# A four-layer block with a deformable convolution on 8 cores: half of the second image's transfers issued by ScalarE, and a new order of steps

## The chip, the cores and the metric

The kernel runs on the eight cores of one Trainium2 chip. Each core takes two of the sixteen images and runs the same program on them, without exchange with the others. The metric is the device time of the slowest core, in microseconds (us). A core has five engines that run their own instruction streams side by side: TensorE (PE, matmuls), VectorE (DVE), ScalarE (ACT), GpSimd (POOL) and SyncE (SP); they wait for each other by semaphores. A transfer between DRAM and on-chip memory (a DMA) is issued by an instruction of one engine's queue and carried out by the core's 16 DMA engines.

## The reference

The input is 16 images of 256 channels of 32x32, in float32. Four layers follow each other, each added to its input and each on a group-normalised copy of it:

```
x = x + L0(_gn(x))   # 1x1 convolution, then attention among channels
x = x + L1(_gn(x))   # 3x3 convolution with weights computed from the data
x = x + L2(_gn(x))   # depthwise 3x3 and 1x1 convolution with pruning
x = x + L3(_gn(x))   # deformable convolution (DCNv3), 16 groups of 16 channels
```

Only the fourth layer matters here. Per pixel and group, offsets and a softmax mask for 9 taps are computed from a normalised depthwise convolution. Each tap then reads a projected copy of the image at a fractional place:

```
samp = (v00 * (1 - wx) + v01 * wx) * (1 - wy) + (v10 * (1 - wx) + v11 * wx) * wy
out = einsum('hwpc,hwp->hwc', samp, mask)      # sum over the 9 taps p
result = out @ out_w + out_b
```

## The kernel before, in words

Each core has image 0 and image 1 in its memory throughout. The fourth layer turns the sampling into matmuls: a tap's bilinear weights are written as a row of weights over the neighbourhood of a pixel (up to 4 pixels away), and TensorE multiplies bands of such rows with blocks of the projected image.

The stages of this layer for an image are these. **Hats**: ScalarE (L1617, L1620) makes the triangular weight functions of the offsets. **Rows**: 18 units are built in nine twos, which are called w0 to w8 here. For each two VectorE multiplies hats (L1473) and adds the end diagonals (L1501), TensorE sums over the taps into its accumulators (L912), and ScalarE copies the ends (L1794) and the sums (L1802, called the eviction of the two here) to a slot. There are two slots, the tile `partial` and the tile `om`, which take turns; for image 1 w5 and w7 go to `om`, w6 and w8 to `partial`. Four DMAs (L639, 192 KB each) then write the slot into the DRAM scratch `taps_dram`. **Sampling**: the image's outputs are cut into four quarters. A quarter reads its band of rows back from `taps_dram` in 12 DMAs (L521, eight of 288 KB and four of 96 KB, in two halves b = 0 and 1), and needs its near blocks of the projected image (16 DMAs of 128 KB an image, L581, from `img_dram` into memory that earlier weights leave free, the tiles `wdw`, `weights` and `rows`). TensorE multiplies them in two parts (L940), ScalarE evicts each (L1812), TensorE projects (L954) and adds far points (L955), VectorE adds to the result (L1521), and a DMA stores it (L661). Quarters 0 and 1 need the rows of w0 to w4, quarters 2 and 3 all of them; quarters 0 and 2 need near blocks 1 to 8, quarters 1 and 3 near blocks 9 to 16. Image 1's quarters use the places `band`, `work`, `band` and `hats_spread`; GpSimd blanks `work` (L1927) after VectorE's copy to `mixed` (L1444), and `hats_spread` (L1941) after the eviction of w8.

The waits among these steps are: VectorE builds at most two steps ahead of TensorE's sums; its second step in a two waits for the ends of the two before; TensorE's first step in a two waits for the eviction two before; ScalarE's ends wait until the slot's earlier writes have landed.

Each engine's program is made of streams, one for each stage and image. A table (`ORDER`) says in which order an engine's streams advance by a step: a capital is image 0, a small letter image 1, with F first, N near blocks, L loads, S side (offsets and masks), H hats, P far points, W rows, X sampling. So the order in which an engine runs its work is written out by hand. All DMAs of the stages above are on SyncE's queue, except that ScalarE issues the second half (b = 1) of the loads of quarters 2 and 3 of image 1 (`two_queues`).

## Time and profile before

| | |
|---|---|
| time, median of 3 runs (lowest to highest) | 601.06 us (600.8 to 606.3) |
| the profiled execution: time, span of its slowest core | 607.09 us, 605.3 us |
| spans of the eight cores | 589.3 to 605.3 us |
| busy, of the span: TensorE, VectorE, ScalarE, GpSimd | 440.3 us (73%), 414.6 (68%), 246.3 (41%), 106.3 (18%) |
| the chain that ended last: VectorE, TensorE, issue, ScalarE, SyncE's queue | 35%, 27%, 13%, 12%, 7% |

The shares are means over stages with different limits, so they say little of one stage. In rows of a timeline a row is one instruction or a run of the same ones; SPq and ACTq are the DMA issues of SyncE's and ScalarE's queues, and their duration is that of the issue, not of the transfer. Idle time in brackets is that of the engine just before the row, with the instruction that released it.

### The profile page before, as it was taken

The page shows a single profiled execution, that of the slowest core. Times are in us where ns is not written, and L with a number is a line of the kernel's source. Part 1 is how long each engine was busy: PE and PEld are TensorE (multiplying, and loading weights), DVE is VectorE, ACT ScalarE, POOL GpSimd, SP SyncE. Part 2 cuts the span into 40 slices and gives each one's busy share as a digit, 9 for nine tenths or more (in the row PEclk, how much of TensorE's full clock was granted, in tenths as well). Part 3 has the DMA queues.
Part 4 walks back from the last instruction along what each step waited for, and adds up shares of the span by engine and source line. Part 5 has one row for each costly group of instructions (what it writes and reads, how often), then busy time and mean ns, then how long its engine had stood idle before and what let it go on. Part 6 is the DMA issues. An engine that isn't in the chain of part 4 may idle for free.

```text
span 605.3 us, 9370 instructions; the slowest of 8 cores (589.3 to 605.3 us)
## 1 busy us (share of the span) xinstructions
PE 440.3 (73%) x3874; PEld 228.8 (38%) x3874; DVE 414.6 (68%) x623; ACT 246.3 (41%) x357; POOL 106.3 (18%) x67
## 2 busy tenths in 40 slices
PE   0699878766647688788489973579987869773595
PEld 0266432211122253445255331134655445242474
DVE  2300428999999787379999899998958768942010
ACT  0532342111131553357952764268737546231010
POOL 5100123354414010101010303210210010044000
PEclk9999899987788799799686996898799989987698
DMA  8999940000000000021460354858768596798761
GB/s 250 345 352 349 345 151 1 1 0 0 1 1 2 0 1 0 1 78 62 167 174 20 71 135 108 293 132 210 209 157 228 121 249 140 226 232 224 209 206 48
DMA packets 86876, 83.21 MB, mean 137 GB/s; under 512 B 59312, under 2 KB 68528, under 8 KB 86064
## 3 DMA queue, kind: packets, MB, share of 16 engines
q1 hardware_dynamic: 85152, 79.28, 45.1%
q10 hardware_dynamic: 1296, 2.75, 1.4%
q0 software_dynamic: 384, 0.56, 0.4%
q8 instruction: 31, 0.51, 0.3%
q14 instruction: 13, 0.11, 0.1%
HBM read 35.72 MB, written 46.86 MB: 136 GB/s over the span
## 4 chain that ended last, share of the span: by engine, by line
DVE 35%; PE 27%; issue 13%; ACT 12%; SPq 7%; DMA 3%; POOL 3%; POOLq 0%; DVEq 0%; ACTq 0%
PE ps L696 6%; PE ps L912 5%; DVE hats_spread L1473 5%; PE ps L940 4%; SPq L639 3%; SPq L521 3%; DVE work L1156 3%; PE ps L954 3%; DVE xp_qx L1089 3%; DVE work L1164 3%; PE ps L721 2%; DVE partial L1473 2%; ACT hats_spread L1617 2%; DMA early_weights<-weights_in 2%; DVE om L1473 2%
## 5 line engine op out<-in xcount | busy, mean ns | idle before, releaser
L912 PE MATMUL ps<-hats_spread,cst 64*64 64x384 f32 (+1 forms) x504 | 66.2, 584 | 18.6 <-DVE hats_spread L1473 12.8
L770 PE MATMUL ps<-work,early_weights 64*64 64x512 f32 x288 | 45.6, 734 | 31.3 <-DVE near_samp L1156 12.9
L912 PE MATMUL ps<-partial,cst 64*64 64x384 f32 (+1 forms) x252 | 50.5, 535 | 18.1 <-DVE big L1473 11.2
L912 PEld LDWEIGHTS ps<-hats_spread,cst 64*64 64x64 f32 x504 | 23.8, 152 | 52.5 <-issue 25.1
L1521 DVE SCALAR_TENSOR_TENSOR big<-ps,cols,big 128x256 f32<-128x256 f32 x8 | 3.5, 480 | 56.4 <-PE ps L955 56.4
L1812 ACT ACTIVATE near_samp<-ps 128x512 f32<-128x512 f32 x16 | 9.6, 598 | 75.5 <-PE ps L940 75.5
L954 PE MATMUL ps<-near_samp,wout 128*128 128x256 f32 x128 | 34.5, 417 | 3.5 <-ACT near_samp L1812 3.5
L1473 DVE TENSOR_TENSOR hats_spread<-hats_spread 128x1344 f32<-128x1344 f32 x21 | 32.3, 1551 | 5.3 <-PE ps L912 5.0
L912 PEld LDWEIGHTS ps<-partial,cst 64*64 64x64 f32 x252 | 17.8, 142 | 46.8 <-issue 20.5
L770 PEld LDWEIGHTS ps<-work,early_weights 64*64 64x64 f32 x288 | 9.9, 152 | 64.8 <-DVE near_samp L1156 20.3
L1164 DVE TENSOR_TENSOR work<-work 128x1024 f32<-128x1024 f32 x16 | 33.9, 2117 | 0.5
L1473 DVE TENSOR_TENSOR hats_spread<-xp_qx,hats_spread 128x1344 f32<-128x1344 f32 x21 | 32.1, 1548 | 0.5 <-PE ps L912 0.4
L954 PEld LDWEIGHTS ps<-near_samp,wout 128*128 128x128 f32 x128 | 25.7, 206 | 10.3 <-ACT near_samp L1812 4.2
L912 PE MATMUL ps<-om,cst 64*64 64x448 f32 (+1 forms) x132 | 28.7, 573 | 0.2 <-DVE hats_spread L1473 0.2
L912 PE MATMUL ps<-big,cst 64*64 64x384 f32 (+1 forms) x120 | 25.6, 564 | 0.0
L828 PE MATMUL ps<-weights,work 128*128 128x432 f32 x64 | 24.8, 535 | 0.8 <-ACT work L1765 0.8
L1802 ACT ACTIVATE partial<-ps 128x448 f32<-128x448 f32 x26 | 23.5, 1011 | 2.9 <-PE ps L912 2.8
L1620 ACT ACTIVATE hats_spread<-hats_spread 128x1152 f32<-128x1152 f32 (+2 forms) x18 | 23.8, 1324 | 0.6
L696 PE MATMUL ps<-xp_qx,early_weights 128*128 128x512 f32 x32 | 16.6, 662 | 8.1 <-ACT xp_qx L1656 6.1
L1794 ACT ACTIVATE partial<-hats_spread 64x128 f32<-64x128 f32 x32 | 13.9, 434 | 20.0 <-DVE hats_spread L1501 17.4
L849 PE MATMUL ps<-band,wdw 64*64 64x512 f32 (+1 forms) x144 | 18.4, 662 | 4.7 <-ACT band L1656 4.7
L1473 DVE TENSOR_TENSOR partial<-xp_qx,hats_spread 128x1344 f32<-128x1344 f32 x10 | 15.5, 1552 | 8.2 <-PE ps L912 7.6
(354 smaller groups left out, 984.2 us busy)
## 6 DMA issues: line engine op xcount, KB each, us to landing
taps_dram<-hats_spread SPq DMA_DIRECT2D x13, 1152.0 KB, 17.8
band<-taps_dram SPq DMA_DIRECT2D x44, 288.0 KB
taps_dram<-partial SPq DMA_DIRECT2D x52, 192.0 KB
taps_dram<-om SPq DMA_DIRECT2D x20, 192.0 KB, 4.2
img_dram<-hats_spread SPq DMA_DIRECT2D x2, 1344.0 KB, 25.9
wdw<-img_dram SPq DMA_DIRECT2D x18, 128.0 KB, 3.9
work<-taps_dram SPq DMA_DIRECT2D x8, 288.0 KB
band<-taps_dram SPq DMA_DIRECT2D x22, 96.0 KB
```

Source lines behind the costliest of these rows:

```text
L521: eng.dma_start(to.rearrange("p s g i -> p (s g i)"), cells).then_inc(s_bl[place], 16)
L696: mm = pe.matmul(m.bank(b), w(k), t(k), start=(k == 0), stop=(k == K - 1))
L770: mm = pe.matmul(ps[g * SIDE:(g + 1) * SIDE, 4 + 2 * (i % 2) + h - 4 * f, :], w2x[rows_in, i // TAPS, i % TAPS, g * SIDE:(g + 1) * SIDE], ...
L828: mm = pe.matmul(m.bank(4 + t % 4, OM), m.acc[:, k, t * P:(t + 1) * P], wt("om_w", k), start=(k == 0), stop=(k == K - 1))
L849: mm = pe.matmul(o.rearrange("p (h w) -> p h w", w=W), wdw[rows_in, stage, k, 3 * i + j, :], shifted_in[rows_in, first + i - 1:last + i - ...
L912: mm = pe.matmul(ps[turned(x, a), 4 + a, to], ident[rows_in, rows_in], planes[rows_in, j, source], start=(k == 0 and j == 1), stop=(step = ...
L940: mm = pe.matmul(o, near_of(quarter, pair, turn)[:, g * CG:(g + 1) * CG], band_at(place, pair)[:, :, place_at:place_at + z - a, g, :], sta ...
L954: pe.matmul(o, wout[:, gq, half * P:(half + 1) * P], samp[:, gq, :], start=(gq == 0), stop=False)
L1164: vec.tensor_tensor(o, o, t, ALU.add).then_inc(s_v, 1)
L1473: return build(vec.tensor_tensor(o, hatys[half][:, :, 3 * i:3 * i + 3, :].rearrange("p e j a -> p j e a"), cells, ALU.mult))
L1620: act.activation(flat, flat, ACT.Relu, bias=1.0, scale=-1.0).then_inc(signal, 1)
L1802: act.activation(bass.AP(o.tensor, o.offset + RUN, [list(o.ap[0]), [RUN, D - 2]] + skew), bank(4 + a, (D - 2) * HG).rearrange("p (d i g) - ...
```

## The change

For image 1, half of the row writes (x = 1 of each pair, 18 DMAs), all 16 near blocks and the second half of the band loads of quarters 0 and 1 too (12 DMAs) are issued by ScalarE. Two functions, `near_blocks` and `write_rows`, hold what SyncE's program had in place, and ScalarE has two new streams (`writes`, R, and `near`). The table of orders is another for every engine; the diff shows that of ScalarE alone.

```diff
-STREAMS = {"first": "F", "near": "N", "loads": "L", "side": "S", "hats": "H", "far": "P", "rows": "W", "sample": "X"}
+STREAMS = {"first": "F", "near": "N", "loads": "L", "side": "S", "hats": "H", "writes": "R", "far": "P", "rows": "W", "sample": "X"}
...
     "scalar":
-        "F f F S f S3 s S s3 S2 s2 S s S L s S4 s5 S7 s S2 s S3 s2 S s S2 s S2 s2 S2 s5 S H3 s2 H S H s2 W2 s2 W2 H "
-        "W H W s H W3 s H W3 H W2 h W2 h3 X W2 X w2 X2 h w2 h X w2 h X w h w3 X h X w2 h w4 x w x w l x2 l x4",
+        "F f F f s2 S4 s2 S s S2 s S s S s S3 s S s4 S6 s S3 s S3 s2 S s S4 s3 S2 s5 S H s2 H3 S N s2 H s W s W H W4 "
+        "H W2 s H W2 H2 s h W4 L h W h W X2 W2 h w h w X r X w2 h r w2 h X r h X h w R w h w2 n X r X r w2 l r w2 n "
+        "r n w2 n r w2 r x2 l2 x2 l x4",
...
         def two_queues(n, quarter):
 
-            return n == batches - 1 and quarter >= 2
+            return n == batches - 1
 
...
+        def near_blocks(eng, n):
+
+            for m in range(batches):
+                eng.wait_ge(s_oms[m], TILES)
+            eng.wait_ge(s_imgw[n], 16 * TILES)
+            for top in range(YB // QB):
+                if top:
+                    yield
+                wait(eng, s_s, 8 * n - 2 + 2 * (top // PAIRS) if n else 0)
+                for j in range(JB):
+                    eng.dma_start(freed[top * JB + j], img_dram[n, top * QB * YI:top * QB * YI + P // BW, R + j * BW:R + (j + 1) * BW, :])\
+                        .then_inc(s_near[top // PAIRS], 16)
+
+        def write_rows(eng, n, w, a, x):
+
+            at = n * TWOS + w
+            half, dx = (2 * w + x) // D, (2 * w + x) % D - R
+            to = taps_dram[n % 2, half]
+            cells = bass.AP(to.tensor, to.offset + (BW + dx + a * SIDE) * DIAGONAL + (R - dx) * RUN,
+                            [[DIAGONAL, SIDE], [ROW, REACHED], [1, RUN]])
+            row = slots[set_of(at)][turned(x, a), a, :]
+            eng.dma_start(cells, row.rearrange("p (r c) -> p r c", r=REACHED)).then_inc(s_w2[set_of(at)][a], 16)
 
...
             def near(n):
                 yield
-                for m in range(batches):
-                    sp.wait_ge(s_oms[m], TILES)
-                sp.wait_ge(s_imgw[n], 16 * TILES)
-                for top in range(YB // QB):
-                    if top:
-                        yield
-                    wait(sp, s_s, 8 * n - 2 + 2 * (top // PAIRS) if n else 0)
-                    for j in range(JB):
-                        load_near(n, top, j, freed[top * JB + j], s_near[top // PAIRS])
+                if n < batches - 1:
+                    yield from near_blocks(sp, n)
 
...
                         sp.wait_ge(s_wrow, 2 * at + a + 1)
                         for x in range(2):
-                            half, dx = (2 * w + x) // D, (2 * w + x) % D - R
-                            to = taps_dram[n % 2, half]
-                            cells = bass.AP(to.tensor, to.offset + (BW + dx + a * SIDE) * DIAGONAL + (R - dx) * RUN,
-                                            [[DIAGONAL, SIDE], [ROW, REACHED], [1, RUN]])
-                            row = slots[set_of(at)][turned(x, a), a, :]
-                            sp.dma_start(cells, row.rearrange("p (r c) -> p r c", r=REACHED)).then_inc(s_w2[set_of(at)][a], 16)
+                            if x == 0 or n < batches - 1:
+                                write_rows(sp, n, w, a, x)
 
...
                 if n == batches - 1:
                     for quarter in range(4):
                         if two_queues(n, quarter):
-                            if quarter > 2:
+                            if quarter:
                                 yield
                             room_for_band(ac, n, quarter)
                             rows_needed(ac, n, quarter)
                             load_blocks(ac, n, quarter, 1)
 
-            run("scalar", first=first, side=side, hats=hats, rows=rows_of_weights, sample=sample, loads=loads)
+            def writes(n):
+                yield
+                if n == batches - 1:
+                    for w in range(TWOS):
+                        if w:
+                            yield
+                        for a in range(2):
+                            ac.wait_ge(s_wrow, 2 * (n * TWOS + w) + a + 1)
+                            write_rows(ac, n, w, a, 1)
+
+            def near(n):
+                yield
+                if n == batches - 1:
+                    yield from near_blocks(ac, n)
+
+            run("scalar", first=first, side=side, hats=hats, rows=rows_of_weights, writes=writes, sample=sample, loads=loads, near=near)
```

ScalarE's program at the end of image 1's rows. Here L1812 evicts a sample, L1794 and L1802 are the ends and the eviction of a two (in the changed kernel L1820, L1802 and L1810; L548 there is a near block, L559 a row write). Before, from w7's eviction on:

```order
172 L1802 ACTIVATE om<-ps 128x7x4x16 x2
173 L1812 ACTIVATE near_samp<-ps 128x512
174 L1794 ACTIVATE partial<-partial 64x2x4x16
175 L1794 ACTIVATE partial<-om 64x2x4x16
176 L1794 ACTIVATE partial<-partial 64x2x4x16
177 L1794 ACTIVATE partial<-om 64x2x4x16
178 L1812 ACTIVATE near_samp<-ps 128x512
179 L1802 ACTIVATE partial<-ps 128x7x4x16 x2
180 L521 DMA band<-taps_dram 96x1x256
181 L521 DMA band<-taps_dram 96x1x768 x2
182 L521 DMA band<-taps_dram 96x1x256
```

In the changed kernel, from w7's eviction on:

```order
186 L1810 ACTIVATE om<-ps 128x7x4x16 x2
187 L548 DMA weights<-img_dram 128x1x256 x3
188 L548 DMA rows<-img_dram 128x1x256
189 L559 DMA taps_dram<-om 64x12x64 x2
190 L1802 ACTIVATE partial<-partial 64x2x4x16
191 L1802 ACTIVATE partial<-om 64x2x4x16
192 L1802 ACTIVATE partial<-partial 64x2x4x16
193 L1802 ACTIVATE partial<-om 64x2x4x16
194 L1810 ACTIVATE partial<-ps 128x7x4x16 x2
195 L559 DMA taps_dram<-partial 64x12x64 x2
196 L1820 ACTIVATE near_samp<-ps 128x512 x2
197 L521 DMA work<-taps_dram 96x1x768 x2
```

Near blocks and row writes now stand between the evictions, w8's ends and eviction have moved ahead of both sample evictions of quarter 0, and the half load of `work` (quarter 1) stands behind them.

SyncE's program from quarter 0's last loads on (`band` is quarter 0 and then quarter 2, `work` quarter 1). Before:

```order
101 L521 DMA band<-taps_dram 96x1x256
102 L639 DMA taps_dram<-partial 64x12x64 x4
103 L639 DMA taps_dram<-om 64x12x64 x4
104 L521 DMA work<-taps_dram 96x1x768 x2
105 L521 DMA work<-taps_dram 96x1x256
106 L521 DMA work<-taps_dram 96x1x768 x2
```

```order
110 L521 DMA work<-taps_dram 96x1x768 x2
111 L521 DMA work<-taps_dram 96x1x256
112 L639 DMA taps_dram<-partial 64x12x64 x4
113 L581 DMA weights<-img_dram 128x1x256 x3
114 L581 DMA rows<-img_dram 128x1x256
115 L521 DMA band<-taps_dram 96x1x256
116 L521 DMA band<-taps_dram 96x1x768 x2
```

In the changed kernel, where L559 is the row write:

```order
88 L521 DMA band<-taps_dram 96x1x256
89 L559 DMA taps_dram<-om 64x12x64 x2
90 L521 DMA work<-taps_dram 96x1x768 x2
91 L521 DMA work<-taps_dram 96x1x256
92 L521 DMA work<-taps_dram 96x1x768 x2
93 L521 DMA work<-taps_dram 96x1x256
94 L559 DMA taps_dram<-partial 64x12x64 x2
95 L521 DMA band<-taps_dram 96x1x256
96 L521 DMA band<-taps_dram 96x1x768 x2
97 L521 DMA band<-taps_dram 96x1x256
```

The near blocks are gone from it, and each load and each group of writes is half as many.

TensorE's program at quarter 3 of image 0 (L940, in the changed kernel L948), beside a step of image 1's sums (L912, there L920). Before:

```order
320 L940 MATMUL ps<-band,weights 16x2x48 x4
321 L940 MATMUL ps<-band,rows 16x2x48 x4
322 L912 MATMUL ps<-om,cst 64x448 x2
323 L912 MATMUL ps<-om,cst 64x384 x4
324 L912 MATMUL ps<-hats_spread,cst 64x448 x4
325 L912 MATMUL ps<-hats_spread,cst 64x384 x8
326 L940 MATMUL ps<-band,weights 16x2x16 x4
327 L940 MATMUL ps<-band,weights 16x2x48 x8
```

In the changed kernel:

```order
332 L948 MATMUL ps<-band,weights 16x2x16 x4
333 L948 MATMUL ps<-band,weights 16x2x48 x4
334 L948 MATMUL ps<-band,rows 16x2x48 x4
335 L920 MATMUL ps<-om,cst 64x448 x2
336 L920 MATMUL ps<-om,cst 64x384 x4
337 L920 MATMUL ps<-hats_spread,cst 64x448 x4
338 L920 MATMUL ps<-hats_spread,cst 64x384 x8
339 L920 MATMUL ps<-partial,cst 64x448 x2
```

The second part of the quarter, which stood behind the sums of that step, now stands ahead of them.

## Rows read from the trace of the kernel before

**Rows 1.** The cores: span in us and mean granted TensorE clock; the slowest.

```profile
core 4: 605.3 us, clock 0.883
```

**Rows 2.** Timeline, SyncE's queue from 529 us: start us, us, engine, line, operation, out<-in, count.

```profile
529.53 7.15 SPq L639 DMA_DIRECT2D taps_dram<-partial  x4
536.73 4.09 SPq L639 DMA_DIRECT2D taps_dram<-om  x4
540.86 10.07 SPq L521 DMA_DIRECT2D work<-taps_dram  x12
550.97 6.20 SPq L639 DMA_DIRECT2D taps_dram<-partial  x4
557.21 2.00 SPq L581 DMA_DIRECT2D weights<-img_dram  x3
559.25 0.60 SPq L581 DMA_DIRECT2D rows<-img_dram  x1
```

**Rows 3.** The chain of waits that ended last, from 495 us: start us, us, what.

```profile
495.17 3.19 PE ps L940 x96
...
559.25 3.37 DMA rows<-img_dram
...
572.28 3.78 PE ps L954 x8
...
576.57 1.73 PE ps L954 x8
```

**Rows 4.** Timeline, TensorE; in brackets the idle time before and its releaser.

```profile
539.85 0.84 PE L912 MATMUL ps<-partial,cst 64*64 64x384 f32 x4
...
549.28 0.59 PE L955 MATMUL ps<-onehot,mixed 128*128 128x256 f32 x2
562.75 0.52 PE L940 MATMUL ps<-work,wdw 128*16 128x96 f32 x8 [12.88 <-DMA rows<-img_dram]
```

**Rows 5.** Timeline, ScalarE, from w5's eviction to w8's.

```profile
508.30 1.83 ACT L1802 ACTIVATE om<-ps 128x448 f32<-128x448 f32 x2 [0.15 <-PE ps L912]
...
519.15 1.79 ACT L1794 ACTIVATE partial<-hats_spread 64x128 f32<-64x128 f32 x4 [6.36 <-DVE hats_spread L1501]
...
531.14 0.44 ACT L1794 ACTIVATE om<-partial 64x128 f32<-64x128 f32 x1 [8.29 <-DVE om L1501]
...
532.73 1.82 ACT L1802 ACTIVATE om<-ps 128x448 f32<-128x448 f32 x2
...
544.62 0.62 ACT L1812 ACTIVATE near_samp<-ps 128x512 f32<-128x512 f32 x1
545.14 1.74 ACT L1802 ACTIVATE partial<-ps 128x448 f32<-128x448 f32 x2
```

**Rows 6.** Timeline, VectorE: a wait for hats, one for sums, the last row sums.

```profile
453.88 1.36 DVE L1463 TENSOR_TENSOR hats_spread<-hats_spread,early_weights 128x1152 f32<-128x1152 f32 x1 [3.83 <-ACT hats_spread L1620]
...
501.92 1.56 DVE L1473 TENSOR_TENSOR partial<-xp_qx,hats_spread 128x1344 f32<-128x1344 f32 x1 [7.64 <-PE ps L912]
...
535.96 0.28 DVE L1501 TENSOR_TENSOR partial<-partial,hats_spread 128x128 f32<-128x128 f32 x1
```

**Rows 7.** Timeline, GpSimd: the blanking of quarter 1's buffer.

```profile
530.76 6.50 POOL L1927 MEMSET work<- 32x1792 f32 x4 [41.46 <-DVE mixed L1444]
```

**Rows 8.** Tile taps_dram, from 520 us: issue time in ns, min/median/max.

```profile
L521 SPq DMA_DIRECT2D work<-taps_dram x12: 742/742/1083, 540.9 to 550.2; - x12
L639 SPq DMA_DIRECT2D taps_dram<-partial x8: 614/1534/3012, 529.5 to 554.2; - x8
L521 ACTq DMA_DIRECT2D band<-taps_dram x6: 757/776/1350, 559.9 to 564.6; - x6
```

**Rows 9.** Windows: engine busy times, then granted clock, DMA share, GB/s.

```profile
530.00:540.00 10.00, 7.57 (x58) 3.66 (x60) 6.97 (x10) 3.38 (x6) 6.34 (x4) 0.83 0.94 252
...
545.00:550.00 5.00, 4.58 (x20) 3.72 (x20) 0.02 (x1) 1.89 (x3) 3.06 (x1) 1.00 0.76 201
...
555.00:560.00 5.00, 0.00 (x0) 0.00 (x0) 0.00 (x0) 0.00 (x0) 0.00 (x0) 0.50 0.87 196
```

More of the change, by code:

```diff
@@ L112 @@
 PLACES = _at
-STREAMS = {"first": "F", "near": "N", "loads": "L", "side": "S", "hats": "H", "far": "P", "rows": "W", "sample": "X"}
+STREAMS = {"first": "F", "near": "N", "loads": "L", "side": "S", "hats": "H", "writes": "R", "far": "P", "rows": "W", "sample": "X"}
 ORDER = {
     "sync":
-        "s S2 W s S2 s S X S s S3 s W s W s W N s N W s W2 X W N W N X W w2 X w2 X2 n w2 n w X2 n x2 w2 x w n x5",
+        "s S3 s S4 W s2 S2 s3 W X s W2 N W2 s N3 W X W2 X W w2 X w2 X2 w n w2 X2 x w x w x w x5",
     "tensor":
[3 rows of a table removed]
[3 rows of a table added]
     "vector":
[7 rows of a table removed]
[6 rows of a table added]
     "scalar":
-        "F f F S f S3 s S s3 S2 s2 S s S L s S4 s5 S7 s S2 s S3 s2 S s S2 s S2 s2 S2 s5 S H3 s2 H S H s2 W2 s2 W2 H "
-        "W H W s H W3 s H W3 H W2 h W2 h3 X W2 X w2 X2 h w2 h X w2 h X w h w3 X h X w2 h w4 x w x w l x2 l x4",
[3 rows of a table added]
     "gpsimd":
-        "F f S3 s S s S5 s W S3 s4 S s5 S2 s S s P s P X w p3 x",
+        "F S f S2 s S s S5 s S3 s2 S s7 S2 s S W s P2 s X w p3 x",
 }
@@ L577, in _ @@
             assert fills == FILLS
-            def load_near(n, top, j, to, signal):
-                sp.dma_start(to, img_dram[n, top * QB * YI:top * QB * YI + P // BW, R + j * BW:R + (j + 1) * BW, :]).then_inc(signal, 16)
             def load_band(n, quarter):
```

19 rows, old and new, of the table ORDER are left out of this document.

## The prediction

> **What bounds the kernel now.** I read the clocks of the cores first. Core 4 is the slowest, at a span of 605.3 us [rows 1], and all that follows is read on it. Then comes the chain of waits that ended last, from 495 us on. It runs on VectorE until the rows of image 1 are built (VectorE's last sum of ends starts at 535.96 [rows 6]). From there it goes over to SyncE's queue, and it comes back to TensorE by one row: the transfer of the last near block of image 1, 559.25 and 3.37 us long [rows 3]. So next I read SyncE's own rows from 529 us on [rows 2]. They stand end to end: four writes of w6, four of w7, twelve loads for quarter 1, four writes of w8, the last four near blocks, then its halves for quarters 2 and 3. The queue issues without a pause from 529.53 to 559.85, and what stands at its end is late by the sum of what stands ahead. The near blocks need none of this: they wait only for image 0's sampling matmuls. They are issued at 557.21 and after because 27.7 us of other issues stand ahead of them.
>
> TensorE shows the price [rows 4]. Its last matmul of quarter 0 ends at 549.87, and quarter 1 starts at 562.75 after 12.88 us of idle time. From there to the end of the span it is 42.5 us (605.3 - 562.75). ScalarE, meanwhile, has room. Between the evictions of w5, w6, w7 and w8 its rows [rows 5] leave 9.0 us (510.13 to 519.15, with a group of hats in it that the new order has done earlier), 8.3 us (the idle time before 531.14) and, from 534.55 on, 6.1 us until TensorE's last sum of rows ends at 540.69 [rows 4].
>
> **The change, part by part: the row stage up to w5.** Two things move there. VectorE waits 3.83 us at 453.88 for hats that ScalarE makes behind two evictions of samples [rows 6]. The new order puts the hats ahead of them, which gives 0 to 3 us. On TensorE both parts of image 0's last quarter now stand ahead of a step of sums for which VectorE waits 7.64 us at 501.92 [rows 6]. The second part was behind them. One part takes 3.19 us there [rows 3], so VectorE can go on up to 3 us later, unless the quarter itself starts earlier; SyncE, freed of half the writes, can bring its load forward by what two of them cost, 1.2 to 3.1 [rows 8]. The hats' gain may come back as a wait at 501.92, where the gain of an early start ends. I take +1 for both together, with 4 either way. The ten row writes of w0 to w4 that ScalarE takes over lie in idle time of an engine that is 41% busy. Four near blocks and four of these writes stand beside the last evictions of image 0's samples, for which ScalarE waits on TensorE anyway.
>
> **w5 to w8 on ScalarE.** Nothing here shows a row write issued by ScalarE. On SyncE one takes 0.61 us at least, 1.53 at the median, 3.01 at most; the twelve loads of quarter 1 take 0.74 each at the median; ScalarE's loads of the same scratch take 0.78, at most 1.35 [rows 8]. The long writes stand where the queue had been filled by twelve loads without a pause, the short ones where it had not. So I take 0.76, nearest to ScalarE's own load, and keep 3.0 as the other end. A near block costs 0.67 (three in 2.00 us [rows 2]). After w5's eviction come six loads and two writes, 6 x 0.78 + 2 x 0.76 = 6.2 us in 9.0. After w6's come eight near blocks and two writes, 8 x 0.67 + 1.5 = 6.9 in 8.3. After w7's come four near blocks, two writes and the ends of w8, 2.7 + 1.5 + 1.7 = 5.9 in 6.1. All of it fits, the last with 0.2 to spare, so TensorE and VectorE see no new wait. A write that cost over 0.9 would begin to push w8's eviction back, since what waits behind it in ScalarE's program is that eviction.
>
> **w8 and the start of quarter 1.** In the new order w8's eviction stands ahead of both evictions of quarter 0. It can start as TensorE ends, 540.69, and takes 1.74 [rows 5], so 542.4, where before it began at 545.14. ScalarE's two writes end at 543.9. The evictions of quarter 0 follow; the later of them ended at 545.24 [rows 5], and the new one waits for the same matmuls. ScalarE's half of quarter 1's load takes 6 x 0.78 = 4.7, so 549.9. SyncE's half waits for GpSimd's blanking of the buffer, which took 6.50 us from 530.76 [rows 7], and is released by a copy of VectorE that the new order makes after w8's first products, about 533 by the rows of VectorE, so it ends at 539.5 instead of 537.26. SyncE's loads end near 544, and SyncE's half of w8's writes near 545.5. So ScalarE's half is last. From the last issue of a near block to the first matmul that needed it there passed 562.75 - 559.85 = 2.9 us [rows 2, 4]. With that quarter 1 would start at 552.8.
>
> Bytes give a second bound. Twelve loads (2688 KB) and w8's writes (768 KB) are 3.54 MB. At the 252 GB/s that the core moved from 530 to 540 [rows 9] this takes 14.0 us from 539.5, so 553.5. I take 554 and a gain of 562.75 - 554 = 8.75 us.
>
> The Trainium skill has a rule that speaks against more ("DMA: Bandwidth & Descriptors", section "Issuing engines are not separate DMA queues"): DMAs started by several engines run on the same 16 DMA engines, so several issuers save only the sequencer's time, which is usually small beside the transfer. The issues here fill 30 us end to end, so this trace so far agrees with it only in that the saving is one of issue time; what it would make of the time is the first rival.
>
> **After quarter 1.** I keep the 42.5 us. The halves for quarters 2 and 3 are not late next: w8's rows land about 549, the load for quarter 2 is issued by 555 on both queues, and in the new schedule quarter 2 would want it about 570. Quarter 3's half on SyncE waits for a blanking that w8's eviction releases and ends near 560. The near blocks cost nothing at the end, since they are issued more than 20 us before they are needed; without that cover they would cost what they do now.
>
> **The sum** is -8.75 + 1 = -7.75, so a span of about 597.5. The profiled execution took 607.09 us, 1.0% above the median of the three runs shown (601.06). With 599.3 for it, the median comes to 601.06 x 599.3 / 607.09 = 593.4; I say 593.
>
> **Rivals.**
>
> *The DMA engines are full, not the queue.* They are busy 0.94 of the time from 530 to 540, and 0.76 to 0.87 after that, while only 196 to 201 GB/s are moved [rows 9]. At 201 GB/s, and with w7's 768 KB still under way at 539.5, 4.33 MB take 21.5 us, so quarter 1 starts at 561; without w7's part and at 196, at 557.6. That is a gain of 2 to 5, less 1: span 601 to 604, time 596.5 to 600, say 598. Against it speaks that the share falls as the queue issues row writes with pauses between. The rule of the Trainium skill named above, in its section "Issuing engines are not separate DMA queues", would give this case. Chance 0.21.
>
> *ScalarE's issue time enters the chain* (the other side). If a row write costs ScalarE the 3.0 us of SyncE's slowest [rows 8], then after w5's, w6's and w7's evictions it overruns its room by 1.7, 3.0 and 4.4. These add, because VectorE and TensorE wait for ends and evictions two twos back. Ahead of quarter 1's loads come another 4.5 for w8's writes, 13.6 in all. Loads at 1.35 would add 3.4 to that half. Against a gain of 7.75 this gives +6 to +9, so a span of 612 and a time of 608. It decides from about 2.1 us a write (some 6 us of delay for each us of it). For it: all long writes stood in a queue that had just taken loads, which is what ScalarE's will be. Against it: ScalarE's own six loads had a median of 0.78 with one at 1.35 [rows 8]. Chance 0.14.
>
> *More than I count.* If the stall at the hats goes whole (3) and nothing is lost at 501.92, and the shorter gap keeps TensorE's clock, which stood at 1.00 before it and at 0.50, its lower level, towards its end [rows 9], the first half of quarter 1's projection takes the second's 1.73 and not 3.78 [rows 3], 2 us. The gain is 8.75 + 3 + 2 = 13.75: span 591.6, time 587. Chance 0.08.
>
> That quarter 1 waits for something that the change leaves alone is spoken against by its releaser, the near block [rows 3, 4]; its loads had all been issued by 550.93.
>
> **Chances and range.** The forecast has 0.57. Below 1% (6 us) no difference can be told from none here, so the bounds are 595.05 and 607.07. Faster takes the last rival and four fifths of the forecast with a few hundredths of the first rival: 0.56. The same takes the rest of the first rival, the late end of the forecast, and the mild end of the second rival: 0.31. Slower is the second rival: 0.13. The range reaches from 585, below the last rival's price, to 604, past the first rival's; the second rival's lies outside.
>
> **What would show it.** After: quarter 1's first matmul within 16 us of the end of the rows' sums (22 before), released by a band load and not by a near block; ScalarE's row writes under 0.9 us; no wait of VectorE or TensorE for ScalarE's ends between 510 and 541; near blocks all issued before w8's eviction. Writes of 2 us on ScalarE, w8's eviction later than before, or loads that land over 6 us after their issue would make it wrong.

## The result, and the profile after

The changed kernel takes 606.44 us (median of 20 runs, 602.36 to 619.47) where the kernel before takes 603.17 (20 runs, 600.58 to 607.85): a ratio of 1.0051, with a 95% interval of 1.003 to 1.0072. That is half a per cent slower; 593 was forecast, and the range ended at 604. In the profiled execution (608.50 us) the slowest core is now core 0, with a span of 606.7 us, 1.4 more than core 4 had [rows 1]. A core whose granted clock was under 0.87 in the mean of an execution took longer there, whatever the kernel, and is left out of all means over cores below.

Held against the slowest core of before, the 1.4 us come in three parts. The sums of image 1's rows end at 544.3 us and not at 540.7, 3.6 later. Quarter 1 starts 16.4 us behind them and not 22.1, 5.7 earlier. From there to the end it is 46.0 us and not 42.5, 3.5 longer. So the gain behind the sums is there, though smaller than forecast, and it is taken back on both sides of it.

**Ahead of it.** The timeline of ScalarE after (start us, us, engine, line, operation, out<-in, count, in brackets the idle time before and its releaser; L548 is a near block, L559 a row write, L1802 the ends of a two, L1820 the eviction of a sample):

```profile
523.13 3.13 ACTq L548 DMA_DIRECT2D wdw<-img_dram  x3
526.30 1.34 ACTq L559 DMA_DIRECT2D taps_dram<-partial  x2
527.69 2.76 ACTq L548 DMA_DIRECT2D wdw<-img_dram  x1
530.47 3.86 ACTq L548 DMA_DIRECT2D weights<-img_dram  x3
534.43 0.43 ACT L1802 ACTIVATE om<-partial 64x128 f32<-64x128 f32 x1 [11.01 <-issue]
...
545.37 1.45 ACTq L559 DMA_DIRECT2D taps_dram<-partial  x2
...
548.01 5.62 ACTq L521 DMA_DIRECT2D work<-taps_dram  x6
561.26 6.64 ACTq L521 DMA_DIRECT2D band<-taps_dram  x6
```

In ScalarE's program the ends of w7 stand behind eight near blocks and two row writes, and they start at 534.43, as the eighth of these blocks has been issued (530.47 + 3.86). What they had waited for on VectorE, the sums of ends, was done at 530.74:

```profile
530.47 0.27 DVE L1509 TENSOR_TENSOR om<-om,hats_spread 128x128 f32<-128x128 f32 x1
...
536.25 0.42 DVE L1452 COPY mixed<-ps 128x256 f32<-128x256 f32 x1 [4.04 <-ACT om L1802]
```

VectorE then waits 4.04 us for those ends. TensorE's next sums, the first of w8, wait 5.25 us for w7's eviction: in the program a two's first step waits for the eviction of the two directly before it, not of the one before that. The timeline of TensorE:

```profile
537.92 3.68 PE L920 MATMUL ps<-hats_spread,cst 64*64 64x448 f32 x10 [5.25 <-ACT om L1810]
...
560.70 0.52 PE L948 MATMUL ps<-work,wdw 128*16 128x96 f32 x8 [7.62 <-issue]
...
578.83 4.94 PE L948 MATMUL ps<-band,wdw 128*16 128x32 f32 x192 [3.42 <-issue]
```

In [rows 5] nothing lay between VectorE's sums and these ends. The tile img_dram (issue time in ns, min/median/max) tells what a near block cost on ScalarE, and taps_dram, from 515 to 540 us, what a row write cost:

```profile
L548 ACTq DMA_DIRECT2D wdw<-img_dram x9: 587/1138/2757, 493.3 to 527.7; - x9
L548 ACTq DMA_DIRECT2D weights<-img_dram x6: 522/621/1593, 530.5 to 536.1; - x6
L559 ACTq DMA_DIRECT2D taps_dram<-om x4: 613/670/749, 515.6 to 538.0; - x4
```

Core 0 is the worst of the eight here. The same eight near blocks took 5.7 to 11.2 us on the eight cores, and TensorE waited 0 to 5.3 us for ScalarE behind them, 2.1 in the mean.

**Behind it.** SyncE's timeline after, where [rows 2] stood without a pause:

```profile
543.30 5.38 SPq L521 DMA_DIRECT2D work<-taps_dram  x6
548.72 2.69 SPq L559 DMA_DIRECT2D taps_dram<-partial  x2
561.17 6.16 SPq L521 DMA_DIRECT2D band<-taps_dram  x6
```

SyncE waits 9.8 us between its writes of w8 and its half of quarter 2's load, which may start only when w8's rows have landed. The chain of waits that ended last (start us, us, what) names that landing:

```profile
550.80 10.32 DMA taps_dram<-partial
```

Windows of five us (engine busy times, then granted clock, DMA share, GB/s) show the DMA engines full ahead of the end of the sums, still at work while the landing is waited for, and all but empty just behind it, as the loads that had waited are only then being issued:

```profile
520.00:525.00 5.00, 3.54 (x36) 1.63 (x32) 4.97 (x4) 3.23 (x6) 0.00 (x0) 1.00 1.02 281
525.00:530.00 5.00, 3.61 (x44) 1.15 (x36) 5.00 (x7) 0.00 (x0) 0.00 (x0) 1.00 1.08 295
...
550.00:555.00 5.00, 3.08 (x15) 2.37 (x13) 1.14 (x3) 0.00 (x0) 2.44 (x1) 1.00 0.89 255
555.00:560.00 5.00, 0.00 (x0) 0.00 (x0) 0.00 (x0) 0.00 (x0) 0.00 (x0) 0.57 0.74 232
560.00:565.00 5.00, 4.30 (x136) 4.33 (x140) 0.00 (x0) 0.00 (x0) 0.00 (x0) 0.50 0.21 48
```

So quarter 2 starts at 578.83, though quarter 1 started 2.05 us earlier than on core 4 before. From 550 to 560 the DMA engines move 232 to 255 GB/s, from 560 to 565 only 48.

### The profile page after: what moved, and what is told of

It is laid out like the page before. It is cut to its first block, busy times and chain, and to the rows that moved or that the text cites. A ratio compares the mean times of both kernels' runs of the same rounds, so it can differ in the third digit from the quotient of the medians.

```text
span 606.7 us, 9371 instructions; the slowest of 8 cores (592.4 to 606.7 us)
## 1 busy us (share of the span) xinstructions
PE 440.4 (73%) x3874; PEld 229.8 (38%) x3874; DVE 414.7 (68%) x623; ACT 246.8 (41%) x357; POOL 103.4 (17%) x67
## 4 chain that ended last, share of the span: by engine, by line
PE 18%; DVE 14%; issue 6%; DMA 3%; ACTq 3%; SPq 3%; POOL 2%; ACT 1%; POOLq 0%; DVEq 0%
PE ps L920 8%; PE ps L962 4%; PE ps L948 4%; DVE hats_spread L1481 3%; SPq L521 2%; DVE partial L1481 2%; DMA taps_dram<-partial 2%; ACTq L548 2%; ACTq L521 1%; POOL band L1964 1%; DVE big L1481 1%; DVE hats_spread L1471 1%; DMA band<-taps_dram 1%; PE ps L963 1%; POOL work L1950 1%
## 5 line engine op out<-in xcount | busy, mean ns | idle before, releaser
L920 PE MATMUL ps<-hats_spread,cst 64*64 64x384 f32 (+1 forms) x504 | 61.7, 542 | 11.4 <-DVE hats_spread L1481 5.6
L778 PE MATMUL ps<-work,early_weights 64*64 64x512 f32 x288 | 46.7, 751 | 27.9 <-DVE near_samp L1164 14.6
L920 PE MATMUL ps<-partial,cst 64*64 64x384 f32 (+1 forms) x252 | 53.2, 559 | 18.1 <-DVE big L1481 12.7
L920 PEld LDWEIGHTS ps<-hats_spread,cst 64*64 64x64 f32 x504 | 23.5, 140 | 40.9 <-issue 28.4
L920 PEld LDWEIGHTS ps<-partial,cst 64*64 64x64 f32 x252 | 18.4, 148 | 50.0 <-issue 22.6
L962 PE MATMUL ps<-near_samp,wout 128*128 128x256 f32 x128 | 32.5, 399 | 5.0 <-ACT near_samp L1820 5.0
L1820 ACT ACTIVATE near_samp<-ps 128x512 f32<-128x512 f32 x16 | 9.5, 597 | 60.9 <-PE ps L948 40.6
L1172 DVE TENSOR_TENSOR work<-work 128x1024 f32<-128x1024 f32 x16 | 32.1, 2009 | 0.6
L920 PE MATMUL ps<-om,cst 64*64 64x448 f32 (+1 forms) x132 | 27.3, 541 | 2.0 <-issue 2.0
L1810 ACT ACTIVATE partial<-ps 128x448 f32<-128x448 f32 x26 | 23.5, 1012 | 11.4 <-PE ps L920 11.3
L920 PE MATMUL ps<-big,cst 64*64 64x384 f32 (+1 forms) x120 | 27.0, 591 | 0.0
L1802 ACT ACTIVATE partial<-hats_spread 64x128 f32<-64x128 f32 x32 | 13.9, 436 | 28.0 <-DVE hats_spread L1509 20.7
L704 PE MATMUL ps<-xp_qx,early_weights 128*128 128x512 f32 x32 | 19.1, 745 | 8.1 <-ACT xp_qx L1664 6.1
L948 PE MATMUL ps<-band,wdw 128*16 128x96 f32 (+1 forms) x800 | 18.3, 254 | 9.1 <-issue 9.1
L1097 DVE SCALAR_TENSOR_TENSOR xp_qx<-xp_qx,cols 128x992 f32<-128x992 f32 (+1 forms) x16 | 22.1, 1379 | 0.3
```

The costliest lines, as they stand in the source:

```text
L704: mm = pe.matmul(m.bank(b), w(k), t(k), start=(k == 0), stop=(k == K - 1))
L778: mm = pe.matmul(ps[g * SIDE:(g + 1) * SIDE, 4 + 2 * (i % 2) + h - 4 * f, :], w2x[rows_in, i // TAPS, i % TAPS, g * SIDE:(g + 1) * SIDE], ...
L920: mm = pe.matmul(ps[turned(x, a), 4 + a, to], ident[rows_in, rows_in], planes[rows_in, j, source], start=(k == 0 and j == 1), stop=(step = ...
L948: mm = pe.matmul(o, near_of(quarter, pair, turn)[:, g * CG:(g + 1) * CG], band_at(place, pair)[:, :, place_at:place_at + z - a, g, :], sta ...
L962: pe.matmul(o, wout[:, gq, half * P:(half + 1) * P], samp[:, gq, :], start=(gq == 0), stop=False)
L1097: tap = vec.scalar_tensor_tensor(out=o, in0=shifted_in, scalar=weight, in1=o, op0=ALU.mult, op1=ALU.add)
```

## The stages of all runs

A single core says little of a change of a few us. The table gives means over the cores of one profiled execution of each kernel, in us, with the number of cores counted in brackets; *landed* is the last landing event of a load or write in the trace. The ratio is that of the time, the slowest core's, to the kernel before on the same chip. The last column is the mean span of the cores over all executions, less that of the kernel before in the same comparison, with a standard error of 0.4 to 0.7 us (1.2 in run 8).

| kernel (cores) | sums end | w8 evicted to w8's rows landed | sums end to quarter 1 | quarter 2's load landed | quarter 2 starts after that | quarter 1 to end | end | ratio (95%) | all executions |
|---|---|---|---|---|---|---|---|---|---|
| before (8) | 534.0 | 13.3 | 22.5 | 569.8 | 2.0 | 40.5 | 597.0 | 1 | 0 |
| changed (8) | 538.6 | 15.3 | 17.0 | 572.0 | 0.1 | 42.5 | 598.0 | 1.0051 (1.003 to 1.0072) | not recorded |
| 1 queues, old order (6) | 539.0 | 5.6 | 19.0 | 569.5 | 3.9 | 38.6 | 596.6 | 0.9985 (0.9939 to 1.0032) | +0.4 |
| 2 new order, old queues (8) | 536.4 | 16.4 | 25.5 | 575.9 | 1.9 | 40.1 | 602.0 | 1.0108 (1.0061 to 1.0155) | +6.9 |
| 3 quarter 2's half later (8) | 537.0 | 15.7 | 17.1 | 575.6 | 0.1 | 46.7 | 600.7 | 0.9979 (0.9941 to 1.0016) | +3.6 |
| 4 before, near blocks early (6) | 531.3 | 14.6 | 19.7 | 568.8 | 0.1 | 45.8 | 596.8 | 1.0058 (1.0017 to 1.01) | +2.0 |
| 5 w8's writes first (6) | 535.8 | 6.2 | 20.0 | 566.2 | 3.4 | 37.5 | 593.2 | 0.9951 (0.9883 to 1.0018) | -1.5 |
| 6 near blocks on SyncE (8) | 533.7 | 15.4 | 16.8 | 566.8 | 0.1 | 43.3 | 593.8 | 0.9954 (0.9904 to 1.0004) | -1.6 |
| 7 both (6) | 532.8 | 6.2 | 19.9 | 563.8 | 4.0 | 38.4 | 591.1 | 0.9916 (0.9856 to 0.9975) | -3.9 |
| 8 before, reordered (5) | 531.4 | 10.4 | 30.5 | 567.0 | 9.7 | 38.1 | 599.9 | 1.014 (1.0058 to 1.0223) | +5.4 |
| 9 w8's writes on ScalarE (8) | 534.7 | 10.3 | 19.4 | 565.3 | 4.2 | 38.5 | 592.6 | 0.9913 (0.9835 to 0.999) | -4.0 |
| 10 as 7, old order (8) | 533.1 | 5.8 | 20.0 | 564.1 | 2.9 | 37.6 | 590.7 | 0.9904 (0.9853 to 0.9955) | -3.8 |
| 11 changed again (4) | 536.0 | 15.0 | 16.4 | 569.4 | 0.1 | 42.6 | 595.0 | 0.9969 (0.9922 to 1.0017) | +1.0 |

How the table is read: where quarter 2 starts 0.1 us after its load has landed, the load has set its start; where it starts 2.9 us or more after, TensorE and ScalarE had still been at quarter 1, and the way from quarter 1 to the end is then at its shortest, 37.5 to 38.6 us. Two executions of one kernel, the changed one in its row and in run 11 (eight and four cores), differ by 2.6 us in the sums' end and by 3.0 in the end, but by at most 0.6 in the stretches between stages. So small differences are read from the stretches, or from the last column, and not from the moments of one execution.

The sums' lateness has two parts, which the second table separates. It puts the kernels together by their order and by who issues image 1's near blocks, and gives the moment at which the evictions of w0 and w5 end and the stretch from there to the end of the sums (means over the cores, in us):

| order, near blocks issued by | kernels | w0 evicted | w5 evicted | w5 to the sums' end |
|---|---|---|---|---|
| of before, SyncE | before, 4, 8 | 436.7 to 438.2 | 501.8 to 504.3 | 29.2 to 29.7 |
| of before, SyncE | 10 | 437.6 | 501.6 | 31.4 |
| of before, ScalarE | 1 | 437.8 | 501.9 | 37.1 |
| new, SyncE | 2, 6, 7, 9 | 444.7 to 445.4 | 504.9 to 508.1 | 28.0 to 28.5 |
| new, ScalarE | changed, 3, 5, 11 | 444.8 to 447.2 | 505.8 to 509.0 | 29.3 to 30.0 |

In the mean of its kernels the new order is 8 us late at w0 already, on whatever queue the DMAs are, and 4.3 at w5; at both moments every kernel of the order of before is earlier than every kernel of the new one. Behind w5 the near blocks on ScalarE add 1.3 us in the new order and 6 to 8 in the order of before.

## The experiments

In the orders below n is a step of image 1's near blocks, w its row writes (on ScalarE its ends or an eviction), h its hats, r a two's row writes on ScalarE, x a step of sampling, l a half load on ScalarE; capitals are image 0.

**1: the moved DMAs, in the order of before.** Is it the order or the queues that makes the sums late? The changed code, with the order of before on four engines. On ScalarE the issues are put into the order of before:

```diff
-X w2 X2 h w2 h X w2 h X w h w3 X h X w2 h w4 x w x w l x2 l x4
+X w2 r X2 h w2 r h X w2 r h X w h w r w2 n X r h X w2 h l r w2 n r n w2 n r x w x w r l2 x2 l x4
```

> The moved DMAs with the order of before on TensorE, VectorE, GpSimd and SyncE (ScalarE's order of before with the new issues put in). Order theory (the new order alone makes the sums of image 1's rows end some 4.6 us later, and the queues are worth what is seen behind the sums): sums end as before, quarter 1 starts 17 us after them instead of 22.5, the tail behind it is 2 us longer, so 3.5 us faster than before, ratio 0.994. Queue theory (ScalarE's issues crowd the DMA engines and push the ends of w7 back, whatever the order): sums end 3 to 5 us late here too, ratio 1.000 to 1.006.

Measured: 0.9985 (0.9939 to 1.0032), with the sums 5 us late. Each theory held by half: the sums are late, as the queue theory says, and the time is all the same no longer than before. The sums lose it all behind w5 (37.1 us from there to their end, 29.7 before); up to w5 this order is not late. The timeline of ScalarE on core 4 of this run shows the delay at its clearest:

```profile
514.69 8.26 ACTq L548 DMA_DIRECT2D wdw<-img_dram  x1
...
531.76 0.43 ACT L1802 ACTIVATE om<-partial 64x128 f32<-64x128 f32 x1 [15.12 <-issue]
```

A single near block took 8.26 us to issue, just behind the twelve loads of quarter 0 on both queues, and VectorE then waited 7.37 us for those ends. That the end does not suffer fits the second column of the table: w8's rows land 5.6 us after their eviction here, since both halves of quarter 1's load stand elsewhere (SyncE's half is issued from 535.76 on, 11 us before the writes, ScalarE's behind them).

**2: the new order, with the queues of before.** The kernel before with the table of the changed one, without the new streams, and SyncE's tail as before:

```diff
-w2 X w2 X2 w n w2 X2 x w x w x w x5
+w2 X w2 X2 w n w2 n X2 n x2 w2 x w n x5
```

> The new order on TensorE, VectorE, GpSimd and for ScalarE's computations, with all DMAs on the queues of before and SyncE's tail as before. Order theory: the first evictions of image 1 are 5 to 9 us late as in the changed kernel, the sums end 4 to 5 us late, and quarter 1 starts 22 us after them: 4 to 5 us slower than before, ratio 1.007 to 1.008. Queue theory: sums end within 1.5 us of before, ratio 1.000 to 1.003.

Measured: 1.0108 (1.0061 to 1.0155), the sums 2.4 us late and quarter 1 25.5 us behind them. The order costs something where the queues stay, as much as the order theory said (1.007 to 1.008 lies in the interval) or more. More than half of it is not in the sums: SyncE's tail comes 3 us later against them, with the near blocks last in it, as before.

**3: quarter 2's half load behind quarter 1's evictions.** In the changed kernel ScalarE's order is changed at one place:

```diff
-r x2 l2 x2 l x4
+r x2 l x2 l2 x4
```

> The changed kernel with one step moved in ScalarE's order: its half of quarter 2's load behind the two evictions of quarter 1's samples, not ahead of them. Tail theory (the evictions wait behind loads that wait for w8's rows to land): quarter 1's samples are evicted as its matmuls end, its projection starts some 3 us earlier, and the time falls by 1 to 2 us against the changed kernel, ratio to before 1.002 to 1.003. Rival (the loads for quarters 2 and 3 set the tail, and they only start later now): the same time as the changed kernel or up to 3 us more, ratio 1.005 to 1.010.

Measured: 0.9979 (0.9941 to 1.0016), while the changed kernel gave 1.0051 in the comparison above and 0.9969 in run 11, so the time of the slowest core does not tell; it lies below what both theories said. The mean over all executions does: 3.6 us longer than before, where run 11 has 1.0. In the stages the evictions come as the matmuls end, and quarter 2's load lands 21 us after w8's rows and not 16; quarter 1 to the end takes 46.7 us. On core 0:

```profile
577.86 4.49 PE L948 MATMUL ps<-band,wdw 128*16 128x32 f32 x192 [11.38 <-issue]
```

TensorE is idle for 11.38 us ahead of quarter 2. The tail theory fell: whatever earlier evictions gain is less than what later loads cost, and the loads behind w8's rows set the tail.

**4: the near blocks early, all on SyncE.** The kernel before, with one step moved:

```diff
-X2 n x2 w2 x w n x5
+X2 n2 x2 w2 x w x5
```

> The kernel before with one step moved in SyncE's order: the last four near blocks ahead of the loads of quarter 0 and not behind the writes of w8; all on SyncE as before. Queue position (quarter 1 waits for the place of its near blocks in the queue): quarter 1 starts 5 to 6 us earlier, 16 to 17 us behind the sums, as its last load is then the last to be issued, and the time falls by 5 us, ratio 0.991. Bytes (the DMA engines are the limit, so an earlier issue lands no earlier): quarter 1 starts at most 2 us earlier, ratio 0.997 to 1.000.

Measured: 1.0058 (1.0017 to 1.01), slower, where both theories said faster or the same. This tests the prediction's first reading, that quarter 1's wait for near blocks bounds the kernel before. Quarter 1 did start 2.8 us earlier against the sums, but it now takes 45.8 us to the end and not 40.5. On core 0, where quarter 1 waited 12.44 us for a near block before, the timeline of TensorE now reads:

```profile
555.79 0.52 PE L940 MATMUL ps<-work,wdw 128*16 128x96 f32 x8 [9.55 <-issue]
...
574.39 4.94 PE L940 MATMUL ps<-band,wdw 128*16 128x32 f32 x192 [2.83 <-issue]
```

The wait was real, and it was cover. Quarter 2 can't start before its load has landed, and before the change it started only 2.0 us after that. W8's rows landed at 553.5 us in the mean, the same as before, and with them the loads of quarters 2 and 3 came no more than 1.4 us earlier. What quarter 2 did gain (2.9 us) went again behind it: half of it on quarter 3's load, half in the stretch from quarter 3 to the end. There four of the six cores had a mean granted clock of 0.78 to 0.88 and took 18.3 to 20.0 us, the two at 1.00 took 15.6 and 15.9; before, two of eight cores were below 1.00.

**5: SyncE's writes of w8 ahead of its half of quarter 1's load.** The changed kernel, SyncE's order at one place:

```diff
-X2 x w x w x w x5
+X2 x w x w2 x6
```

> The changed kernel with SyncE's two writes of w8 ahead of its half of quarter 1's load, not behind it. Landing theory (quarters 2 and 3 set the end; their loads wait until w8's rows have landed, 15 us after w8's eviction in the changed kernel, as those writes stand behind six loads): w8's rows land 6 to 9 us after the eviction, quarter 2's load 3 to 6 us earlier, quarter 1 starts 1 to 3 us later, the end comes 2 to 4 us earlier than in the changed kernel, ratio to before 0.998 to 1.002. Bytes theory (the DMA engines move the same bytes and are never long without work): w8's rows land earlier, but the loads of quarters 2 and 3 land within 1.5 us of where they did: ratio 1.003 to 1.007.

Measured: 0.9951 (0.9883 to 1.0018). The landing theory holds by its stages: w8's rows land 6.2 us after their eviction and not 15.3, quarter 2's load lands 5.8 us earlier (2.8 of it by earlier sums), quarter 1 starts 3.0 us later against the sums, and the way from there to the end is 37.5 us, that of the engines. The 5.0 us gained there, less the 3.0 at quarter 1, are what this order of writes is worth behind the sums.

**6: near blocks on SyncE.** The changed kernel, with SyncE issuing all near blocks in its pauses around w4's writes:

```diff
-X2 w n w2 X2 x w x w x w x5
+X2 w n w n3 w X2 x w x w x w x5
```

> The changed kernel with the 16 near blocks of image 1 on SyncE, between its writes of w3, w4 and w5; ScalarE keeps the row writes and the half loads. Blocking theory (near blocks that ScalarE issues into full rings hold back the ends of w7 behind them): no wait of VectorE for the ends of w7 on any core, the sums end 1 to 3 us earlier than in the changed kernel, and the end follows by 1 to 3 us, ratio to before 1.000 to 1.003. Rival (bytes: the same transfers a little earlier or later set the end whatever the sums do): the end moves by less than 1 us, ratio 1.004 to 1.006.

Measured: 0.9954 (0.9904 to 1.0004); the sums end at 533.7, where before they ended at 534.0. On its slowest core VectorE's last wait in the rows is 0.52 us, for sums, and on no core did VectorE or TensorE wait over 0.2 us for ScalarE behind w5. Of the 4.9 us against the changed kernel's 538.6, 3.7 are there at w5 already, no more than executions of the new order differ by there, and 1.2 come from the stretch behind it, in which most of ScalarE's near blocks had stood. The chain on the slowest core still holds 11.84 us for the landing of w8's rows:

```profile
542.50 11.84 DMA taps_dram<-partial
```

**7: both edits.** The two edits in one.

> Both edits in one: near blocks on SyncE ahead of w5's writes and SyncE's writes of w8 ahead of its half of quarter 1's load. Landing and blocking theories: their gains add, 3 to 6 us faster than the changed kernel, ratio to before 0.995 to 1.000. Bytes theory: within 2 us of the changed kernel, ratio 1.002 to 1.006.

Measured: 0.9916 (0.9856 to 0.9975), faster than before. Over all executions it is 3.9 us shorter than before, where 5 has 1.5 and 6 has 1.6, so the two gains add.

**8: the same idea on one queue.** The kernel before, with no issue moved:

```diff
-X2 n x2 w2 x w n x5
+X2 n2 x w x w2 x6
```

and on ScalarE `h w6 x2 l` for `h w4 x w x w l`. So on SyncE the last near blocks stand ahead of w6's writes and quarter 0's load, and w8's writes ahead of quarter 1's load; on ScalarE w8's eviction stands ahead of quarter 0's samples.

> The kernel before with SyncE's tail in another order and no issue moved to ScalarE: the last near blocks first, w6's writes ahead of quarter 0's load, w8's writes ahead of quarter 1's load; ScalarE evicts w8 ahead of quarter 0's samples. Landing theory: w8's eviction ends 2 us after the sums (6.2 before), its rows land 6 to 8 us later, quarter 1 starts 2 to 5 us earlier than before, quarter 2's load lands 3 to 5 us earlier, and the end comes 3 to 6 us earlier, ratio 0.990 to 0.995. Bytes theory: the DMA engines stand without work while SyncE waits for w8's eviction, some 4 us, so the loads of quarters 1 to 3 land no earlier than before: ratio 0.999 to 1.006.

Measured: 1.014 (1.0058 to 1.0223), slower than either theory said. The twelve loads of quarter 1 now stand behind w8's four writes on one queue, while ScalarE's half for quarter 2 runs beside them from the landing on. Quarter 1 starts 30.5 us behind the sums, and as quarter 2 starts its load has been there for 9.7 us. W8's rows land 10.4 us after their eviction and not 6 to 8, though no load of quarter 1 stands ahead of them: on core 5 the eviction ends at 536.89, and SyncE is issuing w7's writes until 540.33. On the same core TensorE waits 15.38 us ahead of quarter 1:

```profile
534.29 6.04 SPq L639 DMA_DIRECT2D taps_dram<-om  x4
540.38 3.66 SPq L639 DMA_DIRECT2D taps_dram<-partial  x4
```

```profile
565.97 0.52 PE L940 MATMUL ps<-work,wdw 128*16 128x96 f32 x8 [15.38 <-issue]
```

So the two queues are worth something, once the order on them fits: the second one lets half of quarter 1's load stand beside w8's writes.

**9: all four writes of w8 on ScalarE.** As 7, but SyncE's half load goes first again and ScalarE writes both x of w8:

```diff
-                            write_rows(ac, n, w, a, 1)
+                            for x in range(1 if w < TWOS - 1 else 0, 2):
+                                write_rows(ac, n, w, a, x)
```

> Near blocks on SyncE as in the run with both edits, but all four writes of w8 on ScalarE right after its eviction, and SyncE's half of quarter 1's load ahead of that, as GpSimd's blanking ends. If quarter 1's start is what is left (behind it the time was that of the engines, 38 us): w8's rows land within 9 us of the eviction, quarter 1 starts 17 us after the sums and not 20, and the end comes 1 to 3 us earlier than with both edits, ratio to before 0.987 to 0.991. If the writes again stand behind the half load in the DMA engines: rows land 10 to 13 us after the eviction, quarter 2 is late again, ratio 0.993 to 0.998.

Measured: 0.9913 (0.9835 to 0.999), as 7, but not for the reason given: the rows land after 10.3 us, behind the half load that was issued ahead of them, as the second case said, yet quarter 2 isn't late. Quarter 1 starts 19.4 us behind the sums, not 17. What one transfer gains there another loses.

**10: the queues of 7, in the order of before.** ScalarE still evicts w8 ahead of quarter 0's samples, as in 7.

> The queues of the run with both edits (near blocks on SyncE, w8's writes ahead of SyncE's half of quarter 1's load, row writes and half loads on ScalarE) with the order of before on TensorE, VectorE and GpSimd and on ScalarE up to w5. Blocking theory (near blocks on ScalarE, not the order, made the sums late): sums end as in the run with both edits, within 1.5 us of before, and the ratio to before is 0.989 to 0.995. Order theory, turned round (the new order is what makes room for ScalarE's issues): VectorE waits for ScalarE's ends as in the run of the moved DMAs with the old order, sums 3 us late or more, ratio 0.997 to 1.003.

Measured: 0.9904 (0.9853 to 0.9955), the lowest ratio, though not to be told from those of 7 and 9, and the sums end at 533.1. The blocking theory holds by its numbers: without near blocks on ScalarE the order of before loses 1.7 us behind w5 (31.4 against 29.7), not 7.4. But that the sums end as in run 7 is a balance of two things, as that order reaches w5 3.3 us earlier (501.6 against 504.9) and takes 3.5 longer from there (31.4 against 28.0). On its slowest core SyncE issues without the pause of 9.8 us, and the DMA engines move 240 to 248 GB/s in each window from 550 to 570:

```profile
537.61 1.40 SPq L559 DMA_DIRECT2D taps_dram<-partial  x2
539.05 7.84 SPq L521 DMA_DIRECT2D work<-taps_dram  x6
547.06 4.67 SPq L521 DMA_DIRECT2D band<-taps_dram  x6
```

```profile
560.00:565.00 5.00, 3.02 (x134) 2.90 (x126) 0.00 (x0) 0.60 (x1) 0.00 (x0) 0.84 0.79 248
```

**11: the changed kernel beside 9 and 10.**

> The changed kernel itself, beside the others on the same chip. Every theory: ratio to before 1.002 to 1.008, sums 3 to 5 us later than in the runs with near blocks on SyncE, w8's rows landing 14 to 16 us after its eviction.

Measured: 0.9969 (0.9922 to 1.0017). The stages are those of the first profile (rows landed 15.0 us after the eviction); the ratio is lower than the 1.0051 of the 20 runs, outside the expectation, and the two intervals don't meet. So the change is within 1% of before on either side. Over all executions beside each other the changed kernel is 1.0 us longer than before and run 10 is 3.8 shorter, so the repair is worth 4.8.

## Why the prediction was wrong, step by step

**What bounds the kernel.** The step that failed first. TensorE's 12.88 us ahead of quarter 1 [rows 4] were read as the loss. Experiment 4 took part of them away, and the end came no earlier. What set the end lies one stage on: the loads of quarters 2 and 3, which wait for w8's rows to land, 13.3 us after their eviction. The trace of before had this: quarter 2's load landed 2.0 us before its matmuls, quarter 3's 0.6. A wait on the chain is worth only about as much as the next wait behind it leaves.

**After quarter 1.** "I keep the 42.5 us" rested on w8's rows landing about 549 and a load for quarter 2 issued by 555. On core 0 they landed at 561.1 and the load was issued from 561.17 to 567.9. SyncE's writes of w8 stand behind its half load and beside ScalarE's, and 5.4 us of issue ahead of them became 10.32 us of landing. The way to the end grew to 46.0 us (in the mean over the cores by 2.0). Run 5 took the cause away: the way to the end is 37.5 us there, and 37.6 and 38.4 in runs 10 and 7.

**The row stage up to w5.** The term was mis-sized: +1 was forecast with 4 either way, and w5's eviction ends 4.8 us later in the mean (4.3 over all kernels of either order). The sum looked at two places from 453.88 on. The new order is late ahead of both: w0's eviction ends 9.0 us later in the changed kernel (447.2 against 438.2), and half of that is made good up to w5. Run 2 has it with the queues of before, run 1 does not have it with the queues moved, so it is the order. Which of its moves does it was not tried and stays open.

**w5 to w8 on ScalarE.** "TensorE and VectorE see no new wait" failed, though by less than core 0 suggests. The row writes were sized rightly (0.67 at the median against 0.76), the near blocks not: the eight behind w6's eviction took 11.2 us on core 0 (1.48 + 3.13 + 2.76 + 3.86) and not 5.4, and on the other cores 5.7 to 9.7. That is the second rival's mechanism, in its place but with another instruction. The 0.67 came from SyncE at a DMA share of 0.87 with almost no other queue at work [rows 2, 9]; here both queues issued at once, at a share of 1.08. Which of the two counts was not tried. In the mean over the cores it cost 1.3 us, the difference of the last two rows of the second table. So of the 4.6 us by which the sums end later in the mean, the larger part is the order's. On core 0, the slowest, 1.2 of the 3.6 us are there at w5 and 2.4 come behind it.

**w8 and the start of quarter 1.** The mechanism held: w8's eviction starts as TensorE ends (it ends 1.9 us behind the sums, 6.2 before), ScalarE's half is last, and quarter 1 starts earlier. The size was off: 16.4 us behind the sums on core 0 (17.0 in the mean), with 13.3 forecast and 22.1 before. ScalarE's half was issued about when it was said (9.4 us behind the sums on core 0, 9.2 forecast). What was mis-sized is the way from its last issue to the first matmul: 2.9 us were taken from a near block at the end of a queue, and it took 7.1. The second bound, by bytes at 252 GB/s, gave 14.0 us from SyncE's first load on; from 543.30 to 560.61, where the last load landed, it was 17.3.

**The rivals.** The first, the full DMA engines, came true for the start of quarter 1 in part (a gain of 5.7 us against the sums on the slowest core, 5.5 in the mean, nearer to its 2 to 5 than to the 8.75 forecast). Its 196 to 201 GB/s were two of the four windows of that stretch, the other two having 187 and 277. It does not hold for the end: between 560 and 565 the engines had almost nothing to do, and run 10, whose loads were issued without that pause, ends 4.8 us earlier than the changed kernel over all executions. The rule of the Trainium skill it went with ("DMA: Bandwidth & Descriptors", section "Issuing engines are not separate DMA queues") agrees with run 9, where w8's writes on ScalarE's queue still landed behind SyncE's half load (10.3 us, and 6.2 in run 7). Where it calls the sequencer's time usually small, a measured 8.26 us for one issue in run 1 differs.

## What to carry to other kernels

Before a wait on the chain is priced, look at the next consumer of the same stream: how long before its use did its load land? If that is 2 us, then little more than 2 us can be won there. Put the transfer on which later loads wait ahead of the bulk loads in its queue: that brought w8's rows down from 15.3 us to 6.2. It pays where a second queue takes half of the bulk loads (runs 5, 7 and 10); on one queue the bulk loads behind it came too late (run 8). Let an engine that computes issue DMAs only where its own work leaves room for more than their usual issue time: eight near blocks at 0.67 took up to 11.2 us and not 5.4. And a new order of steps is a change of its own: here it cost more ahead of the sums than the queues did, and the queues of run 7 did as well in the order of before.

## What was not expected of the hardware

The issue time of one and the same size of DMA, 128 KB from img_dram, went from 0.52 us at the shortest on ScalarE's queue (the tile rows above) to 8.26, behind twelve loads on both queues (run 1). And the way from w8's eviction to the landing of its rows was 5.6 to 6.2 us where the writes stood ahead of quarter 1's loads or 11 us behind SyncE's (runs 1, 5, 7 and 10), and 13.3 to 16.4 where a queue had just taken these loads (before, the changed kernel, runs 2, 3, 4, 6 and 11). Runs 8 and 9 lie between, at 10.4 behind w7's writes and 10.3 behind half of quarter 1's load on the other queue.
